# Two chained recurrences: gates of a round from the states of the round before, instead of from the step just made

### Which function is being tuned?

```python
# layer 0, over x (4, 512, 256), h starts at cond_1024
h = tanh(x_t @ Wx + b + h @ Wh)
z = x + h_all
# layer 1, over z, h starts at cond_1024
gate = sigmoid(h @ W[:, :D].T + z_t @ W[:, D:].T + b1)
h = tanh(h * (1 - alpha) + gate * z_t)
out = z + h_all
```

### What does the change do?

Layer 0 is cut into 32 spans of 16 steps. It starts 14 steps ahead of its first kept step and makes steps t = -13 to 31 one after the other, 32 columns wide. Layer 1 stays at 64 chunks of 8 steps and makes 8 rounds instead of 5 sweeps. The gates of round n are made from the states of round n-1, in pieces of two steps (256 columns on ScalarE); the z part of the gate sums is kept in SBUF (`pre`) and put back into PSUM by ScalarE. Rounds 1 to 3 run inside the loop over layer 0 (one step for each t from 6 on); there z and the product of gate and z are made on GpSimd. Round 4 takes its products from GpSimd too. In rounds 5 to 8 VectorE makes that product, one step at a time and four steps ahead. A matmul writes 64 instead of 32 output rows. After round 8 a ninth set of gates is made and compared with the eighth. The inputs come in fewer, larger transfers. The repeat path is also new; it runs only if the comparisons differ.

```diff
-QUAD = 32
-CHUNKS = 64
-STEPS = TIME // CHUNKS
-LAG = 2
-AHEAD = 3
-SWEEPS = 5
+SPANS, LONG, LEAD = 32, 16, 14
+CHUNKS, STEPS, ROUNDS = 64, 8, 8
+HALVES = LONG // STEPS
+PIECE = 2
+PIECES = STEPS // PIECE
+GROUP = 4
+TILE = 64
+LAG = 6
+SLOPED = 2
...
+            def add_z(t, last=False):
+                pool.wait_ge(h0_known, h0_done(t))
+                nc.gpsimd.tensor_tensor(z_of(t % LONG), x_of(t % LONG), end0(t % LONG, last), ALU.add).then_inc(z_ready, 1)
+
+            def gate_z(n, p):
+                pool.wait_ge(gate_ready, job(n, p))
+                nc.gpsimd.tensor_tensor(piece(gated, p), piece(gate, p), piece(z, p), ALU.mult).then_inc(gated_ready, 1)
+
+            for t in range(-STEPS - 1, L0_STEPS):
+                add_z(t, t == L0_STEPS - 1)
+                since = t - (LAG - 1)
+                if since >= 0 and since % PIECE == 0 and since // STEPS < 3:
+                    gate_z(since // STEPS + 1, since % STEPS // PIECE)
+            for p in range(PIECES):
+                gate_z(4, p)
...
+            def block_of(out_rows, rows, w, c, o, start=False):
+                for i in range(P // TILE):
+                    done = nc.tensor.matmul(out_rows[TILE * i:TILE * (i + 1)], w[:, c, o * P + TILE * i:o * P + TILE * (i + 1)], rows,
                                             start=start, stop=False, skip_group_check=True)
+                return done
...
+            def recur0(t):
+                pe.wait_ge(seeded0, t + LEAD)
+                pe.wait_ge(h0_known, h0_done(t - 1))
                 for o in range(NC):
                     for c in range(NC):
+                        done = block_of(sum0(t)[:, o * SPANS:(o + 1) * SPANS], start0(t % LONG)[:, c, :], wh_sb, c, o)
+                done.then_inc(summed0, 1)
+            def gate_product(p, w, rows, os):
+                for o in os:
                     for c in range(NC):
+                        done = block_of(bank_piece(p)[:, :, o, :], rows[:, :, c, :], w, c, o)
+                return done
+            def multiply_z(p, os=range(NC)):
+                return gate_product(p, w1z_sb, piece(z, p), os)
+            def multiply_h(n, p, os=range(NC)):
+                return gate_product(p, w1h_sb, rows1(n - 1, p), os)
+            def wait_h1(n, p):
+                k = PIECE * p
+                pe.wait_ge(h1_ready, h1_done(n - 1, k))
...
+            for t in range(1 - LEAD, L0_STEPS):
+                recur0(t)
+                n = t + LEAD
+                if n <= 6:
+                    part, o = (n + 1) // 2, (n + 1) % 2
+                    if part == 2 and o == 0:
+                        pe.wait_ge(third_loaded, DMA_INC)
+                    done = multiply_x(gates_bank[part], part, 0, GROUP, [o])
+                    if o == 1:
+                        done.then_inc(x_multiplied, 1)
+                since = t - (LAG - 3)
+                if 0 <= since < STEPS:
+                    p, o = since // PIECE, since % PIECE
+                    if since == 0:
+                        pe.wait_ge(w1z_loaded, DMA_INC)
+                        pe.wait_ge(seeded1, PIECES)
+                    if o == 0:
+                        pe.wait_ge(z_ready, z_done(PIECE * p + 1))
+                    done = multiply_z(p, [o])
+                    if o == 1:
+                        done.then_inc(summed1, 1)
...
+            for n in range(5, ROUNDS + 2):
+                for p in range(PIECES):
+                    pe.wait_ge(seeded1, PIECES * (n - 2) + p + 1)
+                    wait_h1(n, p)
+                    multiply_h(n, p).then_inc(summed1, 1)
+                if n == ROUNDS:
+                    pe.wait_ge(checked, 1)
+                    for i in range(2):
+                        count_flags(agree0[:, i].rearrange("p c r -> p (c r)"), start=i == 0)
+            pe.wait_ge(checked, 2)
+            for i in range(2):
+                count_flags(agree1[:, i].rearrange("p c r -> p (c r)"))
+            for p in range(PIECES):
+                pe.wait_ge(checked, 3 + p)
+                for i in range(2):
+                    done = count_flags(flat(agree_gates[:, i], p))
+            done.then_inc(counted, 1)
...
+            def open_gate(n, p, after=False):
+                act.wait_ge(summed1, job(n, p))
+                nc.scalar.activation(piece(gate_after if after else gate, p), bank_piece(p), ACT.Sigmoid).then_inc(gate_ready, 1)
+            def keep(p):
+                nc.scalar.activation(piece(pre, p), bank_piece(p), ACT.Copy).then_inc(kept, 1)
+            def seed1(n, p, bias=False):
+                if n > 0:
+                    act.wait_ge(gate_ready, job(n, p))
+                nc.scalar.activation(bank_piece(p), bias1[:, :, :, :] if bias else piece(pre, p), ACT.Copy).then_inc(seeded1, 1)
...
+            for t in range(1 - LEAD, L0_STEPS):
+                step0(t, t == L0_STEPS - 1)
+                if t == -1:
+                    act.wait_ge(xw_ready, 5)
+                    for p in range(PIECES):
+                        seed1(0, p, bias=True)
+                if t == 2:
+                    for c in range(NC):
+                        act.wait_ge(mixed_ready, c + 1)
+                        nc.scalar.activation(start1(1)[:, c, 1:CHUNKS], mixed[c][:, 0:CHUNKS - 1], ACT.Tanh).then_inc(begun, 1)
+                since = t - LAG
+                if 0 <= since < 3 * STEPS:
+                    n, k = since // STEPS + 1, since % STEPS
+                    if n == SLOPED and k > 0:
+                        square(k - 1)
+                    for c in range(NC):
+                        act.wait_ge(mixed_ready, NC + h1_done(n, k, c))
+                        nc.scalar.activation(state1(k)[:, c, :], mixed[c][:, 0:CHUNKS], ACT.Tanh).then_inc(h1_ready, 1)
+                    if n == SLOPED and k == STEPS - 1:
+                        square(k)
+                since = t - (LAG - 1)
+                if 0 <= since < 3 * STEPS:
+                    n, p = since // STEPS + 1, since % STEPS // PIECE
+                    if since % PIECE == 0:
+                        open_gate(n, p)
+                        if n == 1:
+                            keep(p)
+                    elif n > 1:
+                        seed1(n, p, bias=n == 3)
...
+            for n in range(5, ROUNDS + 1):
+                for k in range(3 if n == 5 else 0, STEPS):
+                    round_step(n, k)
+                    if n > 5 and k == 0:
+                        seed1(n, 2)
+                    if k == (3 if n == 5 else 2):
+                        seed1(n, 3)
+                    if n < ROUNDS and k in (4, 6):
+                        seed1(n + 1, (k - 4) // 2)
+                    if k == 1 and n > 5:
+                        open_gate(n, 3)
+                    if k in (3, 5, 7):
+                        open_gate(n + 1, (k - 3) // 2, after=n == ROUNDS)
+            open_gate(ROUNDS + 1, 3, after=True)
...
+            def mix(n, k):
+                if n > 4:
+                    dve.wait_ge(gated_here, STEPS * (n - 5) + k + 1)
+                elif k % PIECE == 0:
+                    dve.wait_ge(gated_ready, job(n, k // PIECE))
+                for c in range(NC):
+                    if k == 0:
+                        dve.wait_ge(starts_ready, NC * (n - 1) + c + 1)
+                    else:
+                        dve.wait_ge(h1_ready, h1_done(n, k - 1, c))
+                    nc.vector.scalar_tensor_tensor(mixed[c][:, 0:CHUNKS], before1(n, k)[:, c, :], leak[:, c:c + 1], gated[:, k, c, :], ALU.mult, ALU.add)\
+                        .then_inc(mixed_ready, 1)
+            def gate_z(n, k):
+                if n > ROUNDS:
+                    return
+                if k % PIECE == 0:
+                    dve.wait_ge(gate_ready, job(n, k // PIECE))
+                nc.vector.tensor_tensor(gated[:, k, :, :], gate[:, k, :, :], z[:, k, :, :], ALU.mult).then_inc(gated_here, 1)
...
+            def next_starts(n):
+                done = STEPS + (NC + 1) * (n - SLOPED)
+                if n < SLOPED:
+                    for c in range(NC):
+                        dve.wait_ge(h1_ready, h1_done(n, STEPS - 1, c))
+                        nc.vector.tensor_copy(start1(n + 1)[:, c, 1:CHUNKS], state1(STEPS - 1)[:, c, 0:CHUNKS - 1]).then_inc(starts_ready, 1)
+                    return
+                dve.wait_ge(newton, done + 1)
+                for c in range(NC):
+                    dve.wait_ge(h1_ready, h1_done(n, STEPS - 1, c))
+                    nc.vector.tensor_tensor(moves[:, c, 1:CHUNKS], state1(STEPS - 1)[:, c, 0:CHUNKS - 1], sloped[:, c, 1:CHUNKS], ALU.subtract)\
+                        .then_inc(newton, 1)
+                for c in range(NC):
+                    dve.wait_ge(newton, done + 2 + c)
+                    nc.vector.tensor_tensor_scan(start1(n + 1)[:, c, :], slopes[:, c, :], moves[:, c, :], 0.0, ALU.mult, ALU.add).then_inc(starts_ready, 1)
...
+            def compare(agree, one, other):
```

(171 more changed lines are left out.)

509 lines of the change are left out of this document (246 added, 263 removed).

### What does the profiler show before the change?

How to read it: one execution, slowest core, us unless ns; L and a number is a source line. 1 busy time by engine, 2 the same in 40 slices (tenths; PEclk the granted TensorE clock), 3 DMA queues, 4 the chain that set the end, 5 groups by cost and what they waited for, 6 DMA issues and landing times. The chain is left out here.

```text
span 113.9 us, 8918 instructions; the slowest of 8 cores (108.2 to 113.9 us)
## 1 busy us (share of the span) xinstructions
PE 77.4 (68%) x4105; PEld 65.8 (58%) x4105; DVE 68.0 (60%) x331; ACT 54.5 (48%) x284; POOL 0.8 (1%) x6
## 2 busy tenths in 40 slices
PE   5586974577437629999869999589995872765000
PEld 2175973466426618888668778577875762653000
DVE  0033252574347375887888787888788775544900
ACT  5012241464426426768746877477774553333100
POOL 2000000000000000000000000000000000000000
PEclk9999999999999999999999999999999999999965
DMA  3781000000000000000000000000000001011100
GB/s 60 204 244 51 0 6 0 6 9 6 3 6 6 6 0 0 0 0 0 6 0 0 3 0 3 0 0 0 0 0 0 6 17 38 6 52 52 46 12 0
DMA packets 1750, 2.41 MB, mean 21 GB/s; under 512 B 320, under 2 KB 960, under 8 KB 1728
## 3 DMA queue, kind: packets, MB, share of 16 engines
q1 hardware_dynamic: 1728, 2.10, 6.7%
HBM read 1.58 MB, written 0.52 MB: 18 GB/s over the span
## 5 line engine op out<-in xcount | busy, mean ns | idle before, releaser
L175 PE MATMUL acc<-z,w1z_sb 128*32 128x64 f32 x1312 | 27.6, 219 | 8.9 <-issue 8.2
L175 PE MATMUL acc<-h,w1h_sb 128*32 128x64 f32 x1120 | 23.8, 222 | 7.5 <-issue 3.7
L175 PEld LDWEIGHTS acc<-z,w1z_sb 128*32 128x32 f32 x1312 | 22.3, 110 | 9.9 <-issue 9.7
L382 DVE TENSOR_TENSOR gated<-gate,z 128x64 f32<-128x64 f32 x80 | 14.4, 221 | 22.6 <-ACT gate L287 22.6
L175 PE MATMUL acc<-h,wh_sb 128*32 128x64 f32 x1184 | 25.7, 226 | 3.0 <-issue 1.8
L175 PEld LDWEIGHTS acc<-h,w1h_sb 128*32 128x32 f32 x1120 | 18.0, 109 | 12.7 <-ACT h L301 8.5
L287 ACT ACTIVATE gate<-acc 128x64 f32<-128x64 f32 x82 | 13.9, 221 | 23.1 <-PE acc L175 20.1
L301 ACT ACTIVATE h<-mixed 128x64 f32<-128x64 f32 x80 | 16.8, 224 | 14.3 <-DVE mixed L385 14.3
L175 PEld LDWEIGHTS acc<-h,wh_sb 128*32 128x32 f32 x1184 | 20.2, 113 | 4.7 <-issue 3.7
L385 DVE SCALAR_TENSOR_TENSOR mixed<-h,leak,gated 128x64 f32<-128x64 f32 x70 | 16.9, 286 | 0.0
L279 ACT ACTIVATE acc<-xw 128x128 f32<-128x128 f32 x42 | 12.0, 286 | 1.8 <-DVE xw L363 1.8
(11 more groups left out here) (44 smaller groups left out, 35.4 us busy)
## 6 DMA issues: line engine op xcount, KB each, us to landing
x_cols<-x_dram SPq DMA_DIRECT2D x2, 256.0 KB, 5.3
out_dram<-out_cols SPq DMA_DIRECT2D x3, 128.0 KB, 1.8
wx_sb<-wx_dram SPq DMA_DIRECT2D x1, 256.0 KB, 3.2
wh_sb<-wh_dram SPq DMA_DIRECT2D x1, 256.0 KB, 5.7
w1z_sb<-w1z_dram SPq DMA_DIRECT2D x1, 256.0 KB, 6.0
w1h_sb<-w1h_dram SPq DMA_DIRECT2D x1, 256.0 KB, 6.2
out_dram<-out_cols SPq DMA_DIRECT2D x2, 64.0 KB, 1.6
vectors_sb<-vectors_dram SPq DMA_DIRECT2D x1, 4.0 KB, 4.5
```

Of the source, the lines that this page charges most:

```text
L175: last = nc.tensor.matmul(out[QUAD * j:QUAD * (j + 1)], w[:, c, o * P + QUAD * j:o * P + QUAD * (j + 1)], rows, start=start, stop=False, s ...
L382: nc.vector.tensor_tensor(gated[:, u % 2, c, :], gate[:, c, :], z[:, u % STEPS, c, :], ALU.mult).then_inc(gated_ready, 1)
```

### How long did it take before?

| | before |
|---|---|
| median of 3 runs | 116.39 us (115.55 to 116.56) |
| span of the profiled execution, slowest core | 113.9 us |
| TensorE matmul busy | 77.4 us, 68% |
| VectorE busy | 68.0 us, 60% |
| ScalarE busy | 54.5 us, 48% |
| GpSimd busy | 0.8 us, 1% |
| instructions | 8918 |

### What was predicted before the run?

The kernel before was taken as bound by layer 1's step round trip (1.75 us). Terms 9.5 + 16 + 32 + 31 + 4 + 10.5 = 103 us span, 105.5 with 2.5 outside, set at 104 for overlap; range 95 to 113.

### What happened to the run time?

Run time went up by 5.0%.

The changed kernel takes 122.59 us (median of 4, 121.33 to 122.93) against 116.47 us before: a ratio of 1.050, 95% interval 1.041 to 1.060. It is 5% slower, where 104 us had been forecast.

A forecast was written before the change was run, and what follows sets the result against it.

The forecast's parts named there:

- matmul and gate would leave the path of a layer 1 step: Layer 1 steps: mixes stood 1.75 us apart before; mix and tanh alone, 0.75 us, would remain on the path.
- rounds 4 to 8: Layer 1 after layer 0 ends: 40 steps of mix and tanh at 0.77 us, 31 us, plus four scans, 4 us.
- Round 4 with the scan behind it: First round after layer 0 ends and its scan of new starts: 6.2 + 1.0 us.
- The tail: Last tanh to end of span: 7.9 us before, plus about 2.5 us for comparing the ninth gates, 10.5 us.
- Its 18 steps alone: Layer 0 alone, t = -13 to 4: matmul plus tanh at 0.9 us a step, 16 us.
- 1.08 us group of 64 columns: First matmul group of the kernel before, twice the columns; basis for taking 0.9 us per layer 0 step.
- The 27 steps that carry both layers: Steps shared by layers 0 and 1: ScalarE's passes, with a wait for GpSimd, about 1.2 us each, 32 us.
- scans of new starts only for rounds 4 to 8: Passes making new starts in the late rounds: four scans, each about 1.0 us, 4 us.
- the strongest way to the other side: Shared steps: slow GpSimd sum and product keep them at 1.75 us, plus 15 us, about 119 us; slower overall 0.07.

### Why was the prediction wrong?

The forecast was 104 us and faster at 9 in 10; the change takes 122.59 us, 5% more than before. The main cause, the largest of three that the runs take apart, is a serial loop that the new program order makes in round 2: layer 0's next seed stands in VectorE's queue behind a slope, the slope waits for a square, and the square stands in ScalarE's queue behind layer 0's tanh. With the slope taken one step later, and nothing else, the kernel took 116.1 us, 6.5 us less and about what the kernel before took alongside the result (116.5 us; 118.3 us alongside this run, ratio 0.986). Two more costs are each two thirds as large: TensorE's granted clock, which falls to 0.50 where layer 0 runs alone (118.2 us with filler matmuls that kept it at 1.00 there, 4.4 us less), and GpSimd's product on the path of rounds 1 to 4 (118.4 us with the product on VectorE, 4.2 us less). All three taken away give 107.1 us, ratio 0.911 to the kernel before alongside, 0.920 against its 116.5 us.

- That matmul and gate would leave the path of a layer 1 step was right: in rounds 5 to 8 two mixes stand 0.65 to 0.8 us apart, where they stood 1.75 before. That rounds 4 to 8 took 34.8 us where 35 had been forecast is luck. Rounds 5 to 8 took 24.6 us instead of about 28. Round 4 with the scan behind it took 10.2 us instead of 7.2, since its mixes wait for products on GpSimd: with the product on VectorE (and the other two costs taken away) it took 8.3 us. The tail was put at 10.5 us and took 10.2, with all of the comparison of the ninth gates.
- "Its 18 steps alone" at 0.9 us a step, 16 us, failed twice: they took 22.7 us. The price rested on a 1.08 us group of 64 columns, so that 32 columns would cost half. That group was a slow first one: the same group took 0.65 us in the steady sweeps of the kernel before. The group of 32 columns took 0.66 us at full clock, for two changes worked against each other: with 32 output rows a matmul, as before, it took 0.46 us, and 64 output rows cost it 0.20 us. The Trainium skill, "TensorE: Matmul & The Clock Gate", section "LDWEIGHTS (loading the stationary operand)", says that a weight load goes by its columns. The trace agrees in kind, though the load shrinks by more than its columns: 16 loads of 64 columns took 0.58 us (36 ns each), 32 loads of 32 columns 0.49 us in the kernel before (15 ns each). At 1.07 us a step the 18 steps make 19 us; of the rest the clock is 3.1 us (layer 0's tanhs of t = -3 and 4 stand 10.6 us apart, and 7.5 with filler matmuls). The clock was not in the sum at all; the kernel before is granted 1.00 until its last slices.
- "The 27 steps that carry both layers" at 1.2 us each, 32 us, failed by 12.3 us. At full clock, in round 1, two steps took 2.48 us (tanhs at 40.22 and 42.70), so the price of a step free of the loop was right. What the forecast left out is the order of the queues: it added up what ScalarE has to do in a step, and did not ask what stands in front of each instruction in its own queue. Round 2 took 17.0 us for 8 steps instead of 9.6; with the slope a step later it took 11.1 us. With the clock held at 1.00 but the loop left it took 15.9 us, so the loop and not the clock is the larger part there. The sum also has scans of new starts only for rounds 4 to 8. At the turn from round 2 to 3 such passes stand before layer 0's seed, and that one step took 3.1 us; no run took this away. The nine steps from t = 22 to 31 took 14.6 us instead of 10.8.
- That GpSimd "needs so long for its sum and product that the 27 shared steps take 1.75 us" was named as the strongest way to the other side, and its outcome nearly came (they took 1.64 us), but mostly by other means. GpSimd's part is 4.2 us alone and 5.0 us with the other two out of the way. The Trainium skill, "GPSIMD Engine Reference", section "Engine selection", advises VectorE for elementwise work and calls GpSimd about half as fast with two inputs. The trace agrees nearly: 0.73 us for a product of 256 columns, where VectorE needs 0.42 us for another two-input pass of 256 and 0.29 us for a product of 128.

The same arithmetic can run within the forecast's range of 95 to 113 us: with the slopes a step later and the fillers it takes 112.2 us, with the product on VectorE too 107.1.

### What carries over to other kernels?

Work that is off the critical path by its data can be on it by its place in a queue: for every instruction that waits, look at what stands behind it in the same queue, above all at the one that feeds the fastest loop. When a change thins out the work of TensorE into small groups with waits between, look at the granted clock slice by slice, since the span's busy share (78% here, 68% before) does not tell. When two things are changed in a small matmul, price each: here half the columns took 0.19 us off a group, and 64 output rows instead of 32 put 0.20 us back. And a stretch that comes out at its forecast is to be taken apart before it is called right: two errors of 3 us hid in the last five rounds.

### What the hardware did that was not expected

- Waits of 0.41 us in each 1.07 us step were followed by a fall of the granted clock from 1.00 to 0.50 at about 21 us, and idle matmuls of zeros in the same waits (0.50 us for two in the timeline) kept it at 1.00. The Trainium skill, "TensorE: Matmul & The Clock Gate", section "What's actually happening", says that the clock gate is set by how busy TensorE has been. The run with fillers agrees. Yet the kernel before had TensorE busy for only 8.0 us of the 14 us from 20 to 34 us, and was granted 1.00: the busy time of such a stretch alone does not foretell it.
- How much the lower clock costs depends on the shape. With the clock at 0.50 a group of 16 matmuls with 64 output rows took 1.07 us instead of 0.66; the same product as 32 matmuls with 32 output rows took 0.66 us instead of 0.46.
- The granted clock does not show the slow start. In the kernel before the first 64-column group took 1.08 us at a granted clock of 1.00, and the same group took 0.65 us from 14 us on; in the changed kernel the first 32-column group took 1.07 us at 4.84 us, and such a group 0.66 us at 8.54 us, both at 1.00. A price for a matmul is to be read from the steady part.
- A two-input pass on VectorE that met a product on GpSimd (0.72 us long) did not end before it: a pass over 126 columns took 0.86 us where it began with the product and 0.60 us where it began 0.27 us behind it, ending 0.15 us after it both times, and 0.28 to 0.32 us where no product ran.
- The first sweep of the kernel before is slowed by issue gaps on TensorE, idle times for which the profile shows no cause (1.17 us at 26.34, 1.73 us at 30.07, 1.54 us at 34.08). From 43 to 96 us there is none over 1 us in the same loop, but two more come in the last sweep (2.29 us at 97.03, 1.06 us at 100.49). Their cause was not tested.
